# A fused convolution chain and routed feed-forward layer: x issued from a second queue, modulation weights stored once, other warm-up products, and a new order of steps

## The chip, the cores and the metric

The kernel runs on all 8 cores of one Trainium2 chip. Each core works alone on 8 of the 64 batch rows; nothing is exchanged. The metric is the device time in microseconds of the slowest core. The median of three runs before the change is 116.73 us (116.25 to 117.13).

## The reference

The input x is (64, 64, 1024): 64 samples of 64 channels and 1024 positions. The result is `x + ffn(cond(x))`.

`cond` is a chain of four modulated convolutions of width 3, with types same, upsample, same, downsample. Cut to what matters:

```python
s = style @ mw.T + mb                               # one scale per sample and input channel
weight = SCALE * w * s[:, None, :, None]
demod = lax.rsqrt(jnp.sum(weight * weight, axis=(2, 3)) + EPS)
weight = weight * demod[:, :, None, None]           # then the convolution of this type, + b
```

The up- and downsampling layers also blur with [1, 3, 3, 1] / 8. `ffn` takes a row of 1024 positions as a token: a product with `W_up` (1024 x 1024), and, for the one of 4 experts whose gate value is the largest, a low-rank product of rank 8 on top.

## The kernel before, in words

**The arithmetic.** A core holds 8 samples as 4 pairs; index `i` is the pair and `a` (0 or 1) the sample in it. The first half of a sample's chain (`conv_h`: the first layer, giving H) and the other three layers, folded into one table per sample (T, then Q, then R: `make_q`, `make_r`), meet in `conv_y`. The result Y is scaled, transposed (`turn_y`, into tB, then YT) and multiplied by the FFN weights WT in three column regions r = 0, 1, 2, which live in the banks f0B, f1B, f2B (`ffn(j, r, first, end)`: products first to end of 24). `route` on DVE chooses the expert from region 0; `turn_z` and `low_rank` add its part; `add` on DVE adds x, and SP stores the rows. From pair 1 on, each fp32 factor is split into a high and a low part, and three products stand for one.

**Pair 0** is done in plain fp32 without the split, while weights still arrive: `first_h(a)` multiplies X with `h_tab0[a]`, a table that ACT scales with s0; `first_q`, `first_r`, `first_y` follow. The edges of the sequence are computed apart for all samples (`edge_h`, `edge_u`, `edge_v`, `edge_y`).

**The start.** The scales s come from a product of the modulation weights with the condition (`modulate`); the weights lie in the tile `mod`, loaded first. `s` must be on both halves of the 128 partitions, so the 64 columns of each layer's weights are stored twice side by side, and one 128-wide product per layer gives both halves. Before `modulate` the tensor engine runs 5 products on the identity matrix, whose results nobody reads, once POOL has made that matrix; after it, 2 more (`keep_busy`). DVE then forms `s_all` and s0, ACT the tables `h_tab0`, and PE runs `first_h(0)`. `demod` is the product that gives the variances; from it follow the square root on ACT, the inverse on DVE, E3, T0, and `first_q`.

**What sets the order.** Nothing is scheduled by the compiler: each engine has one list of calls, written out by hand in program order, and waits on semaphores. An engine that waits holds back all that stands behind it in its list. All loads and stores are issued by SP in list order: mod, the first-layer table (`h_tab`), x of sample 0, the convolution weights wT, x of sample 1, the q table, the edge data (`edge_in`), a further table, and then the FFN weights and later x.

The tensor engine's list, at the place that the prediction speaks of, reads before: `first_y(0, 1)`, `make_r(1)`, `turn_y(0, 0)`, `first_y(1, 0)`, `first_y(1, 1)`, `conv_h(1, 0)`, `turn_y(0, 1)`, `conv_h(1, 1)`, `make_q(2)`, and then the first FFN products. `turn_y(0, 1)` waits for `yt_lo`, which DVE gives once it has taken sample 0's transpose out of the bank tB (`yt_out(0, 0)`), and for `y_out`, which ACT gives with `y_first(1)`.

Of the kernel before, what the change touches and what calls it, by code (L numbers as in the profile page):

```python
# [13 lines left out]
P = 128  # L14
# [6 lines left out]
def adaln_ffn_kernel(  # L21
# [37 lines left out]
    D = P  # L59
# [25 lines left out]
    with ctx:  # L85
# [10 lines left out]
        mod = sb("mod", [P, MOD_W + L * P])  # L96
        condT, mod_b, conv_b = mod[:, 0:B], mod[:, MOD_B:CONV_B], mod[:, CONV_B:E_BIAS]
        ebias, modwT = mod[:, E_BIAS:MOD_W], mod[:, MOD_W:MOD_W + L * P]
# [17 lines left out]
        warm = sb("warm", [P, 1])  # L116
# [64 lines left out]

        sP, dP = fB[0][:, 0:L * B], fB[0][:, L * B:2 * L * B]
# [13 lines left out]
        s_psum, s_ready, s0_ready = sem("s_psum"), sem("s_ready"), sem("s0_ready")  # L196
# [93 lines left out]
        def _(sp):  # L290
# [77 lines left out]
        def _(act):  # L368
            act.wait_ge(warm_ready, 1)
            nc.scalar.activation(mid[:, 0:1], warm[:], ACT.Sqrt)  # L370
# [167 lines left out]
            def h_table_hi():  # L538
                nc.scalar.activation(stat[:, HI, H_FIRST:Q_TAB, :].rearrange("p t o -> p (t o)"), h_tab32, ACT.Copy).then_inc(h_tab_hi, 1)
# [12 lines left out]
            h_table_hi()  # L552
# [4 lines left out]
            root()  # L557
            fill_t_table()
            q_table_hi()
            fill_r_table(0)  # L560
            first_t()
            fill_r_table(1)
            scale_t(1, 0)
            first_q()
            seed_v1n()
            r_table_hi()
            scale_t(1, 1)
            h_from_psum(0, 0)
            r_from_psum(0, 0)
            h_columns(0, 0)  # L570
            h_from_psum(0, 1)
            ffn_hi(0, 0)
            h_columns(0, 1)
            fill_y_table()
            split_x(1, 0)
            q_split(1, 0)
            q_split(1, 1)
            r_from_psum(0, 1)
            ffn_hi(0, 1)
            y_first(0)  # L580
            ffn_hi(1, 0)
            r_from_psum(1, 0)
            scale_t(2, 0)
            split_x(1, 1)
            yt_out(0, 0)
            ffn_hi(1, 1)
            y_first(1)
            r_from_psum(1, 1)
            scale_t(2, 1)
            yt_out(0, 1)  # L590
            ffn_hi(2, 0)
            h_from_psum(1, 0)
            ffn_hi(2, 1)
            h_columns(1, 0)
            r_split(1, 0)
            q_split(2, 0)
            h_from_psum(1, 1)
            h_columns(1, 1)
            q_split(2, 1)
            scale_t(3, 0)  # L600
            h_split(1, 0)
            h_split(1, 1)
            split_x(2, 0)
            lora_hi()
            y_from_psum(1, 0)
            split_x(2, 1)
            r_split(1, 1)
            yt_out(1, 0)
            scale_t(3, 1)
            z_out(0)  # L610
            split_x(3, 0)
            r_from_psum(2, 0)
            y_from_psum(1, 1)
            h_from_psum(2, 0)
# [3 lines left out]
            h_columns(2, 0)  # L618
            h_from_psum(2, 1)
            h_columns(2, 1)  # L620
            h_split(2, 0)
            q_split(3, 0)
            h_split(2, 1)
            q_split(3, 1)
            r_split(2, 1)
            y_from_psum(2, 0)
            h_from_psum(3, 0)
            yt_out(2, 0)
            z_out(1)
            r_from_psum(3, 0)  # L630
            h_columns(3, 0)
            y_from_psum(2, 1)
            split_x(3, 1)
            h_split(3, 0)
            r_split(3, 0)
            yt_out(2, 1)
            r_from_psum(3, 1)
# [3 lines left out]
            y_from_psum(3, 0)  # L641
# [8 lines left out]
        def _(dve):  # L650
# [290 lines left out]

            scale_s0()
# [6 lines left out]
            blur_v1()  # L949
            invert_root()  # L950
            scales_e3()
            scales_e1_e2()
            first_t()
            edge_h_scale()
            scale_t(1, 0)
            edge_biases()
            blur_v1n()
            first_q()
            q_table_lo()
            r_odd_from_psum(0, 0)  # L960
            edge_u()
            r_table_lo()
            scale_t(1, 1)
            ffn_lo(0, 0)
            edge_v()
            h_table_lo()
            edge_y()
            q_split(1, 0)
            q_split(1, 1)
            r_odd_from_psum(0, 1)  # L970
            split_x(1, 0)
            ffn_lo(0, 2)
            r_odd_from_psum(1, 0)
            ffn_lo(0, 4)
            ffn_lo(1, 0)
            ffn_lo(1, 2)
            scale_t(2, 0)
            split_x(1, 1)
            r_sums(1, 0)
            yt_out(0, 0)  # L980
            ffn_lo(0, 6)
            r_odd_from_psum(1, 1)
            scale_t(2, 1)
            r_sums(1, 1)
            yt_out(0, 1)
            ffn_lo(2, 0)
            ffn_lo(2, 2)
            ffn_lo(2, 4)
            ffn_lo(1, 4)
            h_differences(1, 0)  # L990
            h_differences(1, 1)
            r_split(1, 0)
            q_split(2, 0)
            q_split(2, 1)
            h_split(1, 0)
            ffn_lo(1, 6)
            split_x(2, 0)
            route(0)
            y_from_psum(1, 0)
# [413 lines left out]
```

## Time and profile before

| | |
|---|---|
| median of 3 runs | 116.73 us (116.25 to 117.13) |
| time of the profiled execution | 117.05 us |
| its span (slowest core, number 3) | 115.3 us; the eight cores 114.1 to 115.3 |
| PE busy | 109.4 us, 95% |
| DVE busy | 75.2 us, 65% |
| ACT busy | 60.4 us, 52% |
| chain that ended last | PE 83%, DVE 8%, DMA 5% |

The time holds 1.75 us beside the span (117.05 less 115.3). Busy time of PE counts overlapping products as one stretch, and an fp32 product shows as two records, so `x8` stands for four `matmul` calls on fp32 operands. PEld is the loading of the stationary operand, which overlaps the products. PE is near full in almost all of the span, so what counts is where it starts, at which pace it runs at first, and the few places where it waits.

### The profile page before, as it was taken

To read this page: it belongs to the slowest core of one execution; us is meant where nothing else is said; L and a number is where in the kernel's file an instruction comes from. 1 tells how busy PE (TensorE), PEld (TensorE's weight loads), DVE (VectorE), ACT (ScalarE), POOL (GpSimd) and SP (SyncE) were. 2 spreads that over 40 slices of the span, in tenths; PEclk is the share of its full clock that TensorE was granted. 3 is DMA by queue.
4 is the path that set the end of the run, shared out by engine and by line. 5 is a ranking of instruction groups with operands and counts; after the bars stand their busy time and mean duration, and the time that the engine had idled before them with its cause. 6 is when DMAs were issued, how large, how long until landed. Compare 5 with 4: busy or idle time off the path is not lost.

```text
span 115.3 us, 1937 instructions; the slowest of 8 cores (114.1 to 115.3 us)
## 1 busy us (share of the span) xinstructions
PE 109.4 (95%) x707; PEld 104.8 (91%) x707; DVE 75.2 (65%) x180; ACT 60.4 (52%) x112; POOL 3.1 (3%) x26
## 2 busy tenths in 40 slices
PE   4979999999989999999999999999999999999990
PEld 4958789999879999999999999999999999999980
DVE  3035769869999999499999956686806923503301
ACT  5055679989999993644969224735743030200000
POOL 5000100000000000000000000000000000000000
PEclk9999999999999999999999999999999999999999
DMA  3499999600434500730005600000271000056021
GB/s 94 135 273 284 334 303 343 241 15 0 128 148 121 198 6 0 212 152 0 0 6 182 182 0 0 6 0 0 87 203 77 6 0 0 0 182 182 6 114 68
DMA packets 3801, 12.35 MB, mean 107 GB/s; under 512 B 432, under 2 KB 944, under 8 KB 3792
## 3 DMA queue, kind: packets, MB, share of 16 engines
q1 hardware_dynamic: 3792, 12.23, 33.4%
q8 instruction: 6, 0.10, 0.3%
q14 instruction: 3, 0.02, 0.1%
HBM read 10.13 MB, written 2.10 MB: 106 GB/s over the span
## 4 chain that ended last, share of the span: by engine, by line
PE 83%; DVE 8%; DMA 5%; issue 2%; SPq 1%
PE f2B L1232 15%; PE f1B L1232 14%; PE f0B L1232 11%; PE yB L1205 7%; DMA X<-x_pairs 5%; PE h1B L1166 4%; PE h0B L1122 3%; PE qrB L1191 3%; PE qrB L1179 3%; PE tB L1218 3%; DVE WT L737 3%; PE h0B L1166 3%; PE h1B L1122 2%; PE h1B L1205 2%; PE h0B L1205 2%
## 5 line engine op out<-in xcount | busy, mean ns | idle before, releaser
L1232 PE MATMUL f1B<-WT,YT 128*128 128x384 f32 x96 | 18.3, 339 | 0.0
L1232 PE MATMUL f2B<-WT,YT 128*128 128x384 f32 x96 | 18.1, 338 | 0.0
L1232 PEld LDWEIGHTS f2B<-WT,YT 128*128 128x128 f32 x96 | 16.6, 188 | 0.1
L1232 PEld LDWEIGHTS f1B<-WT,YT 128*128 128x128 f32 x96 | 16.4, 188 | 0.0
L1232 PE MATMUL f0B<-WT,YT 128*128 128x292 f32 x96 | 14.0, 298 | 0.0
L1232 PEld LDWEIGHTS f0B<-WT,YT 128*128 128x128 f32 x96 | 13.3, 188 | 0.1
L1205 PE MATMUL yB<-G,RR 128*128 128x256 f32 x72 | 9.6, 282 | 0.0
L1205 PEld LDWEIGHTS yB<-G,RR 128*128 128x128 f32 x72 | 9.0, 190 | 0.0
L461 ACT ACTIVATE YT<-tB 128x512 fp32r<-128x512 f32 x8 | 4.8, 594 | 7.7 <-PE tB L1218 7.7
L732 DVE TENSOR_TENSOR YT<-tB,YT 128x512 fp32r<-128x512 f32 x8 | 5.5, 690 | 4.8 <-ACT YT L461 4.7
L726 DVE SCALAR_TENSOR_TENSOR Y<-yB,d_all,mid 128x510 f32<-128x510 f32 x6 | 4.5, 746 | 5.9 <-PE yB L1205 5.8
L466 ACT ACTIVATE zT<-tB 96x128 fp32r<-96x128 f32 x4 | 1.1, 273 | 13.1 <-PE tB L1239 13.1
L737 DVE TENSOR_TENSOR WT<-stage,WT 128x584 fp32r<-128x584 f32 (+1 forms) x8 | 6.7, 856 | 0.0
L695 DVE TENSOR_TENSOR G<-H,G 128x771 fp32r<-128x771 f32 x6 | 5.7, 956 | 1.0 <-ACT G L420 0.9
L437 ACT ACTIVATE RR<-R 128x768 fp32r<-128x768 f32 x6 | 5.1, 842 | 2.4 <-DVE R L714 2.4
L450 ACT ACTIVATE mid<-h0B,y_fix,d_all 128x512 f32<-128x512 f32 x3 | 2.3, 780 | 7.1 <-PE h0B L1205 7.1
L1191 PE MATMUL qrB<-Q,stat 128*128 128x256 f32 x45 | 6.0, 285 | 0.0
L420 ACT ACTIVATE G<-H 128x771 fp32r<-128x771 f32 x6 | 5.0, 844 | 2.0 <-DVE H L690 2.0
L719 DVE TENSOR_TENSOR RR<-R,RR 128x768 fp32r<-128x768 f32 x6 | 5.7, 952 | 0.0
L1191 PEld LDWEIGHTS qrB<-Q,stat 128*128 128x128 f32 x45 | 5.5, 188 | 0.2 <-DVE Q L685 0.2
L776 DVE TENSOR_TENSOR rows<-f0B,rows 128x256 f32<-128x256 f32 x4 | 1.7, 420 | 5.8 <-PE f0B L1249 5.8
L1218 PE MATMUL tB<-ident,Y 128*128 128x128 f32 x32 | 4.8, 273 | 0.6 <-DVE YT L732 0.6
(169 smaller groups left out, 202.1 us busy)
## 6 DMA issues: line engine op xcount, KB each, us to landing
rows<-x SPq DMA_DIRECT2D x4, 512.0 KB, 5.5
X<-x_pairs SPq DMA_DIRECT2D x3, 513.0 KB, 5.7
rows<-ffn_w SPq DMA_DIRECT2D x2, 768.0 KB, 13.8
stage<-ffn_w SPq DMA_DIRECT2D x2, 768.0 KB, 10.8
out<-rows SPq DMA_DIRECT2D x3, 512.0 KB, 4.0
stage<-ffn_w SPq DMA_DIRECT2D x2, 584.0 KB, 9.3
X<-x_pairs SPq DMA_DIRECT2D x2, 256.5 KB, 6.6
stage<-lora_b SPq DMA_DIRECT2D x1, 384.0 KB, 5.1
```

Source lines behind the costliest of these rows:

```text
L420: nc.scalar.activation(G[:, a, HI, :, 0:N + 1], h_planes(a), ACT.Copy).then_inc(h_hi, 1)
L437: nc.scalar.activation(RR[:, a, HI, :], R32[:, a, :], ACT.Copy).then_inc(r_hi, 1)
L695: nc.vector.tensor_tensor(G[:, a, LO, :, 0:N + 1], h_planes(a), G[:, a, HI, :, 0:N + 1].bitcast(F32), ALU.subtract).then_inc(h_lo, 1)
L719: nc.vector.tensor_tensor(RR[:, a, LO, :], R32[:, a, :], RR[:, a, HI, :].bitcast(F32), ALU.subtract).then_inc(r_lo, 1)
L732: nc.vector.tensor_tensor(yt[:, LO, :, :], tB[:, :].rearrange("p (c o) -> p c o", o=C), yt[:, HI, :, :].bitcast(F32), ALU.subtract).then_i ...
L737: nc.vector.tensor_tensor(ffn_part(LO, r, c0, c0 + 2), ffn_raw(r, c0, c0 + 2), ffn_part(HI, r, c0, c0 + 2).bitcast(F32), ALU.subtract).the ...
L1122: mm = pe.matmul(hB[a][:, half:half + N], h_tab0[:, a, t, :], xs[t], start=(t == 0), stop=(t == 1))
L1166: mm = pe.matmul(hB[a][:, half:half + N], stat[:, w, H_FIRST + t, :], xs[t][:, m, :], start=(n == 0 and t == 0), stop=(n == 2 and t == 1))
L1191: mm = pe.matmul(dst[:, :, C * r:C * r + 2 * C], stat[:, w, R_TAB + t, :], Q[:, :, m, :].rearrange("p a (j f c) -> p f a j c", f=2, c=C)[: ...
L1205: mm = pe.matmul(dst, RR[:, a, w, P * taps[t]:P * taps[t] + P], G[:, a, m, g, t:t + N], start=(n == 0 and t == 0), stop=(n == 2 and t == 1))
L1218: mm = pe.transpose(tB[:, P * s:P * s + P], Y[:, a, P * s:P * s + P], ident[:])
L1232: mm = pe.matmul(fB[r][:, 0:n], YT[:, j % 2, w, c, :], WT[:, m, c, n0:n0 + n], start=(k == 0), stop=(k == FP - 1))
```

## The change

The diff has five parts.

1. The two loads of pair 0's x are issued by ACT, ahead of all else on it, instead of by SP. SP's later issues move up by two.
2. The modulation weights are stored once (64 columns a layer, not 128). Each product with them is done twice, once for each half of the partitions.
3. s0 has two products of its own ahead of the others, in the bank f1B, and its own semaphore. On DVE `s_all` is still formed first, by `sum_s`, and s0 after it.
4. The warm-up products take a 128 x 128 tile of ones set by DVE in place of the identity made by POOL; 6 of them stand before `modulate`, in place of 5.
5. The lists of ACT, DVE and PE are in another order. `edge_h` stands ahead of `first_h(1)`; `make_r(1)` stands behind `turn_y(0, 1)`, `conv_h(1, 1)` and `make_q(2)` stand among the FFN products; the FFN products of each pair are dealt out otherwise.

```diff
-        mod = sb("mod", [P, MOD_W + L * P])
+        mod = sb("mod", [P, MOD_W + L * C])
-        warm = sb("warm", [P, 1])
+        warm = sb("warm", [P, P])
+        s0P = fB[1][:, 0:B]
...
             sp.dma_start(h_tab32, conv_tabs[:, 0:2, :].rearrange("p t o -> p (t o)")).then_inc(l_h_tab, 16)
-            sp.dma_start(x_cols(0, 0), x_pairs[0, :, 0, :]).then_inc(x0_landed[0], 16)
             sp.dma_start(wT[:], conv_in).then_inc(l_conv_in, 16)
-            sp.dma_start(x_cols(0, 1), x_pairs[0, :, 1, :]).then_inc(x0_landed[1], 16)
...
         def _(act):
+            for a in range(2):
+                act.dma_start(x_cols(0, a), x_pairs[0, :, a, :]).then_inc(x0_landed[a], 16)
             act.wait_ge(warm_ready, 1)
...
             def scale_s0():
+                dve.wait_ge(s0_psum, 1)
+                nc.vector.tensor_scalar(s0[:], s0P, mod_b[:, 0:1], SCALE, ALU.add, ALU.mult).then_inc(s0_ready, 1)
+
+            def sum_s():
                 dve.wait_ge(s_psum, 1)
                 link(nc.vector.tensor_tensor(s_all[:], sP.rearrange("p (i b) -> p i b", b=B),
                                              mod_b.unsqueeze(2).broadcast_to([P, L, B]), ALU.add))
-                nc.vector.tensor_scalar(s0[:], s_all[:, 0, :], SCALE, None, ALU.mult).then_inc(s0_ready, 1)
...
+            sum_s()
             scale_s0()
             scale_s23()
...
-                    pe.matmul(bank[:, 0:P], ident[:], ident[:], start=True, stop=True)
+                    pe.matmul(bank[:, 0:P], warm[:], warm[:], start=True, stop=True)
 
             def modulate():
-                pe.wait_ge(ident_ready, 1)
-                keep_busy(5)
+                pe.wait_ge(warm_ready, 1)
+                keep_busy(6)
                 pe.wait_ge(l_mod, 16)
+                for e in range(2):
+                    mm = pe.matmul(s0P[C * e:C * e + C, :], modwT[:, 0:C], condT, start=True, stop=True, skip_group_check=True)
+                mm.then_inc(s0_psum, 1)
                 for i in range(L):
-                    mm = pe.matmul(sP[:, B * i:B * i + B], modwT[:, P * i:P * i + P], condT, start=True, stop=True)
+                    for e in range(2):
+                        mm = pe.matmul(sP[C * e:C * e + C, B * i:B * i + B], modwT[:, C * i:C * i + C], condT, start=True, stop=True,
+                                       skip_group_check=True)
                 mm.then_inc(s_psum, 1)
...
             demod()
+            edge_h()
             first_h(1)
-            edge_h()
...
-            make_r(1)
+            first_y(1, 0)
             turn_y(0, 0)
-            first_y(1, 0)
             first_y(1, 1)
             conv_h(1, 0)
             turn_y(0, 1)
-            conv_h(1, 1)
-            make_q(2)
+            make_r(1)
             ffn(0, 0, 0, 6)
```

The tensor engine's list at the start, before (each row is a run of `matmul` calls; f2B<-ident is the warm-up, f0B<-mod is `modulate`, h0B<-X is `first_h(0)`, f0B<-s_sq is `demod`, tB<-xs_edge is `edge_h`):

```order
L1063 MATMUL f2B<-ident 128x128 x5
L1070 MATMUL f0B<-mod 128x8 x4
L1063 MATMUL f2B<-ident 128x128 x2
L1122 MATMUL h0B<-X,h_tab 128x256 x4
L1078 MATMUL f0B<-s_sq,w_sum 128x2x8 x2
L1122 MATMUL h1B<-X,h_tab 128x256 x4
L1086 MATMUL tB<-xs_edge,edge_in 128x80 x3
```

The same stretch of the change:

```order
L1069 MATMUL f2B<-warm 128x128 x6
L1076 MATMUL f1B<-mod 64x8 x2
L1080 MATMUL f0B<-mod 64x8 x8
L1069 MATMUL f2B<-warm 128x128 x2
L1133 MATMUL h0B<-X,h_tab 128x256 x4
L1089 MATMUL f0B<-s_sq,w_sum 128x2x8 x2
L1097 MATMUL tB<-xs_edge,edge_in 128x80 x3
L1133 MATMUL h1B<-X,h_tab 128x256 x4
```

Four 128-wide products with `mod` have become ten 64-wide ones, and `edge_h` has moved ahead of `first_h(1)`.

ACT's list around pair 0's second Y, before (YT<-tB is `yt_out`, Y<-f1B is `y_first(1)`, WT is the high part of FFN weights, R and TT the tables of pairs 1 and 2, XS the split x):

```order
L443 ACTIVATE Y<-yB,y_fix,d_all 128x510
L471 ACTIVATE WT<-rows 128x4x384
L430 ACTIVATE R<-qrB,E 64x4x64
L431 ACTIVATE R<-qrB,E 64x4x64
L387 ACTIVATE TT<-t_const,E 128x192
L382 ACTIVATE XS<-X,s 128x513
L461 ACTIVATE YT<-tB 128x8x64
L471 ACTIVATE WT<-rows 128x4x384
L443 ACTIVATE Y<-f1B,y_fix,d_all 128x510
```

and in the change:

```order
L444 ACTIVATE Y<-yB,y_fix,d_all 128x510
L383 ACTIVATE XS<-X,s 128x513
L415 ACTIVATE Q<-qrB,E 128x256
L462 ACTIVATE YT<-tB 128x8x64
L415 ACTIVATE Q<-qrB,E 128x256
L472 ACTIVATE WT<-rows 128x4x384
L444 ACTIVATE Y<-f1B,y_fix,d_all 128x510
```

Between the two Y there stand five instructions now and seven before; the R and TT steps have left this stretch.

## Rows read from the trace of the kernel before

**Rows 1.** The page, the span in 40 slices: busy tenths of PE.

```profile
PE   4979999999989999999999999999999999999990
```

**Rows 2.** Spans and mean granted clock of two cores.

```profile
core 0: 114.5 us, clock 1.000
core 3: 115.3 us, clock 1.000
```

**Rows 3.** Timeline of PE, core 3: start us, us, line, tiles, shapes, records.

```profile
1.52 2.51 PE L1063 MATMUL f2B<-ident 128*128 128x128 f32 x10 [1.52 <-POOL ident L339]
3.82 1.87 PE L1070 MATMUL f0B<-mod 128*128 128x8 f32 x8
5.54 1.20 PE L1063 MATMUL f2B<-ident 128*128 128x128 f32 x4
7.58 3.75 PE L1122 MATMUL h0B<-X,h_tab 128*128 128x256 f32 x8 [0.83 <-DMA X<-x_pairs]
...
15.16 0.92 PE L1129 MATMUL qrB<-T,hq_tab 128*128 128x192 f32 x4
```

**Rows 4.** Timeline of the other engines at the start, core 3.

```profile
0.73 0.20 POOL L337 MEMSET ident<- 128x128 f32 x1 [0.29 <-POOLq L1407]
...
1.65 0.42 SPq L301 DMA_DIRECT2D X<-x_pairs  x1
...
6.16 0.91 ACT L491 ACTIVATE h_tab<-hq_tab,s 128x256 f32<-128x256 f32 x2 [3.93 <-DVE s L828]
...
11.67 0.38 POOL L353 TENSOR_TENSOR xs_edge<-edge_in,s 64x96 f32<-64x96 f32 x1 [9.27 <-DMA edge_in<-conv_edge]
```

**Rows 5.** `first_h` on core 3, records: ns min/median/max, first and last start.

```profile
L1122 PE MATMUL h0B<-X,h_tab x8: 634/634/767, 7.6 to 10.7; 128*128 128x256 f32 x8
...
L1122 PE MATMUL h1B<-X,h_tab x8: 377/380/774, 11.8 to 14.0; 128*128 128x256 f32 x8
```

**Rows 6.** Timeline of PE on core 0: `first_q(0)`.

```profile
14.22 0.89 PE L1129 MATMUL qrB<-T,hq_tab 128*128 128x192 f32 x4
```

**Rows 7.** Page, part 6: the load of `mod`, KB, us from issue to landing.

```profile
mod<-mods SPq DMA_DIRECT2D x1, 266.0 KB, 3.0
```

**Rows 8.** Weight loads of transposes, 96 and 128 columns wide, core 3.

```profile
L1239 PEld LDWEIGHTS tB<-ident,zm x4: 124/124/127, 51.8 to 105.2; 128*96 128x96 f32 x4
...
L1218 PEld LDWEIGHTS tB<-ident,Y x4: 138/140/143, 34.0 to 34.2; 128*128 128x128 f32 x4
```

**Rows 9.** Timeline around the second `turn_y`, core 3.

```profile
23.70 0.84 ACT L414 ACTIVATE Q<-qrB,E 128x256 fp32r<-128x256 f32 x2 [0.41 <-PE qrB L1179]
...
30.92 1.47 ACT L471 ACTIVATE WT<-rows 128x1536 fp32r<-128x1536 f32 x1
...
31.65 1.79 PE L1166 MATMUL h0B<-XS,stat 128*128 128x256 f32 x12
...
32.30 0.77 ACT L443 ACTIVATE Y<-f1B,y_fix,d_all 128x510 f32<-128x510 f32 x1
...
33.16 0.69 DVE L732 TENSOR_TENSOR YT<-tB,YT 128x512 fp32r<-128x512 f32 x1
...
33.99 0.63 PE L1218 MATMUL tB<-ident,Y 128*128 128x128 f32 x4 [0.56 <-DVE YT L732]
...
34.66 0.60 ACT L461 ACTIVATE YT<-tB 128x512 fp32r<-128x512 f32 x1 [0.28 <-PE tB L1218]
```

**Rows 10.** The chain that ended last: start us, us, what.

```profile
20.20 1.73 PE yB L1150 x8
...
34.62 1.41 PE h1B L1166 x12
...
98.61 1.40 PE f2B L1232 x8
```

**Rows 11.** Timeline of `route(3)` on DVE, first and last of 7.

```profile
103.46 0.16 DVE L749 TENSOR_TENSOR lg<-f0B,mod 128x4 f32<-128x4 f32 x1 [2.68 <-PE f0B L1232]
...
104.81 0.19 DVE L766 TENSOR_TENSOR zm<-zm 128x32 fp32r<-128x32 f32 x1
```

More of the change, by code:

```diff
@@ L368, in _ @@
         def _(act):
+            for a in range(2):
+                act.dma_start(x_cols(0, a), x_pairs[0, :, a, :]).then_inc(x0_landed[a], 16)
             act.wait_ge(warm_ready, 1)
-            nc.scalar.activation(mid[:, 0:1], warm[:], ACT.Sqrt)
+            nc.scalar.activation(mid[:, 0:1], warm[:, 0:1], ACT.Sqrt)
             def seed(V, w, n, scale):
@@ L557, in _ @@
             root()
+            seed_v1n()
             fill_t_table()
+            first_t()
+            fill_r_table(0)
+            fill_r_table(1)
+            first_q()
+            h_from_psum(0, 0)
+            h_from_psum(0, 1)
+            h_columns(0, 0)
             q_table_hi()
-            fill_r_table(0)
-            first_t()
-            fill_r_table(1)
+            r_from_psum(0, 0)
             scale_t(1, 0)
-            first_q()
-            seed_v1n()
-            r_table_hi()
+            fill_y_table()
@@ L579, in _ @@
-            ffn_hi(0, 1)
-            y_first(0)
             ffn_hi(1, 0)
-            r_from_psum(1, 0)
[L583 to L587, printed above, removed]
+            y_first(1)
+            split_x(1, 1)
+            yt_out(0, 1)
+            ffn_hi(1, 1)
+            ffn_hi(2, 0)
+            r_from_psum(1, 0)
+            ffn_hi(2, 1)
+            lora_hi()
             r_from_psum(1, 1)
-            scale_t(2, 1)
@@ L607, in _ @@
-            r_split(1, 1)
+            h_from_psum(1, 1)
+            scale_t(3, 1)
+            h_columns(1, 1)
+            split_x(2, 1)
+            y_from_psum(1, 0)
+            r_split(1, 1)
+            h_split(1, 1)
             yt_out(1, 0)
-            scale_t(3, 1)
+            y_from_psum(1, 1)
             z_out(0)
-            split_x(3, 0)
+            h_from_psum(2, 0)
             r_from_psum(2, 0)
-            y_from_psum(1, 1)
-            h_from_psum(2, 0)
             r_from_psum(2, 1)
@@ L948, in _ @@
             variances()
-            blur_v1()
             invert_root()
             scales_e3()
+            blur_v1()
             scales_e1_e2()
             first_t()
+            blur_v1n()
             edge_h_scale()
-            scale_t(1, 0)
+            first_q()
             edge_biases()
-            blur_v1n()
-            first_q()
             q_table_lo()
             r_odd_from_psum(0, 0)
+            scale_t(1, 0)
             edge_u()
-            r_table_lo()
[L963 to L967, printed above, removed]
+            scale_t(1, 1)
+            edge_v()
+            ffn_lo(0, 0)
+            edge_y()
+            r_odd_from_psum(0, 1)
+            scale_t(2, 0)
+            h_table_lo()
+            r_table_lo()
+            scale_t(2, 1)
+            ffn_lo(0, 2)
+            split_x(1, 0)
+            yt_out(0, 0)
+            ffn_lo(0, 4)
             q_split(1, 0)
             q_split(1, 1)
-            r_odd_from_psum(0, 1)
-            split_x(1, 0)
-            ffn_lo(0, 2)
-            r_odd_from_psum(1, 0)
[L974 to L985, printed above, removed]
+            ffn_lo(0, 6)
+            ffn_lo(1, 0)
+            yt_out(0, 1)
+            ffn_lo(1, 2)
+            split_x(1, 1)
+            r_odd_from_psum(1, 0)
             ffn_lo(2, 0)
@@ L1036, in _ @@
             r_sums(3, 0)
+            r_odd_from_psum(3, 1)
+            r_split(3, 0)
+            yt_out(2, 1)
             add(1, 1)
-            yt_out(2, 1)
+            r_sums(3, 1)
+            y_from_psum(3, 0)
+            r_split(3, 1)
+            h_differences(3, 1)
             add(1, 2)
-            r_sums(3, 1)
-            r_split(3, 0)
-            y_from_psum(3, 0)
-            h_differences(3, 1)
             yt_out(3, 0)
+            route(2)
             h_split(3, 1)
-            r_split(3, 1)
-            route(2)
             add(2, 0)
@@ L1283, in _ @@
             ffn(0, 2, 14, 16)
[L1284 to L1286 removed]
             ffn(0, 0, 18, 24)
[L1288 to L1293 removed]
+            ffn(0, 1, 6, 12)
+            make_q(2)
+            ffn(0, 1, 12, 18)
+            conv_h(1, 1)
+            ffn(0, 1, 18, 24)
+            conv_y(1, 0)
+            conv_h(2, 0)
+            turn_y(1, 0)
+            make_r(2)
             turn_z(0)
[L1295 removed]
+            conv_y(1, 1)
             low_rank(0, 0)
             low_rank(0, 1)
[L1298 removed]
             conv_h(2, 1)
             turn_y(1, 1)
+            ffn(0, 2, 16, 18)
             ffn(0, 2, 18, 24)
             low_rank(0, 2)
+            ffn(1, 0, 0, 12)
             make_q(3)
[L1304 to L1308 removed]
             ffn(1, 0, 12, 24)
```

156 lines of the change are left out of this document (72 added, 84 removed).

## The prediction

> **What bounds the kernel now.** I read the slices of the page first: the tensor engine is at nine tenths or more from the fourth of the 40 slices to the last but one, with one dip to eight, in the slice at 32 to 35 us [rows 1]. Behind that dip the work is the same after the change but for its order, so no new order can win there; it can only lose. What is left is the head: when PE starts on real work, at what pace it runs at first, and where it waits before 34.6 us.
>
> The timeline gives two waits of note, 0.83 us for x ahead of `first_h(0)` [rows 3] and 0.56 us ahead of the second `turn_y` [rows 9]. The spread of the cores shows that a delay of the head goes through to the end: core 0 starts `first_q(0)` at 14.22 us and core 3 at 15.16, 0.94 later [rows 3, 6]; their spans are 114.5 and 115.3, 0.8 apart [rows 2]. So I reckon in microseconds of the head, one for one.
>
> The pace is the third thing. The mean granted clock of core 3 reads full [rows 2], yet the same product of X takes 634 ns in `first_h(0)` and 377 to 380 in most of `first_h(1)` [rows 5]: the products of the first 12 us run at the lower level, 1.2 GHz, the rest at 2.4. PE had been idle for 0.83 us ahead of `first_h(0)` [rows 3]. On core 3 the step up falls inside `first_h(1)` (one record there still took 774 ns).
>
> **The change, part by part.**
>
> *Start of `modulate`.* PE now starts at 1.52, when POOL has the identity, and needs 2.30 us for 5 warm-up products (1.52 to 3.82), 0.46 each [rows 3]. A memset of 128 x 128 takes 0.20 us on POOL [rows 4]; on DVE I take the same, from about 0.8, so PE starts near 1.05, and 6 products end at 3.8. The weights landed by then: issued at about 0.74, plus 3.0 us [rows 7]. Gain: nothing, the place is the same.
>
> *`modulate` itself.* Now 8 records in 1.72 us (3.82 to 5.54) [rows 3], 0.215 each, and since only 8 columns stream, that is the pace of the weight load. After the change there are 10 products, 20 records, of half the width. The price of a 64-wide load stands in no row. If it costs half, 20 records take 2.15 us; if the width does not matter, 4.3 us. The nearest row is the weight load of 96 columns, 124 ns against 140 for 128 [rows 8]: 16 ns for 32 columns, so width does count. I take 0.12 a record, near the lower end: 2.4 us, that is 3.8 to 6.2. s0's own products win nothing, since DVE first forms `s_all`, which waits for all 20 records.
>
> The Trainium skill, TensorE: Matmul & The Clock Gate, "Step-by-step: what each phase is for", says that a weight load's time scales with its column count. By that rule `modulate` would take 2.15 us and the forecast would be 0.25 us lower; the trace agrees in direction only, by the 16 ns above.
>
> *To `first_h(0)`.* From 5.54 to the end of the first `h_tab0` (6.16 plus half of the 0.91, about 6.65) is 1.1 us [rows 3, 4]; the chain has the same steps after. So the table is ready at 6.2 + 1.1 = 7.3. x is issued 0.9 us earlier (0.75 in place of 1.65) [rows 4]. The load of sample 0 was the one that PE waited for until 7.58; if it takes as long as now it lands near 6.6, and it no longer decides. `first_h(0)` starts at 7.3 in place of 7.58: gain 0.25 us. Two warm-up products (0.9 us) cover most of the 1.1 us.
>
> *The clock.* PE then runs without a gap from 6.2 in place of from 7.58, 1.4 us earlier. What that does to the step up no row shows. If the step came 1.4 us earlier too, the products in that time would take half as long, and 0.7 us would be won; if it stays, nothing. Cores 0 and 3 show what it is worth: from `first_h(0)` on core 3 to `first_q(0)` are 7.58 us, and core 0 gets to `first_q(0)` 0.94 earlier at about the same start. I take 0.35, the middle.
>
> *`edge_h` ahead of `first_h(1)`.* It waits for POOL's scaled edge data, now at 11.67 + 0.38 = 12.05 [rows 4]. Two issues of about 0.45 us (0.42 and a gap [rows 4]) fewer stand ahead of it, which puts it near 11.1. PE gets there after `first_h(0)` (3.75 us at the lower level [rows 3]) and `demod`, so behind 11.1. So it costs nothing; bounds: nothing to 0.7 us if the load is not earlier.
>
> *The second `turn_y`.* Now `conv_h(1, 0)` starts at 31.65 and takes 1.41 as its sister does [rows 10]; it is over at 33.1, but `turn_y(0, 1)` starts at 33.99 [rows 9]: 0.9 us lost, because DVE takes YT at 33.16, late in its list. After the change ACT has, from the end of `turn_y(0, 0)`: YT (0.60), one Q (0.42), WT (1.47), Y (0.77), 3.25 us, less about 0.1 for each start that overlaps the end before it [rows 9]. PE has one `first_y` (1.73) and `conv_h(1, 0)` (1.41) in the same stretch, 3.15 us [rows 10], and DVE's YT (0.69) stands right behind `split_x`. They meet: the wait is 0 to 0.2. The R and TT steps that left this stretch come later, where PE has 18 products of region 0 that don't need them. Gain 0.7; bounds 0 to 0.9.
>
> *The rest of the order.* I followed the waits of PE through pairs 1 to 3 in the changed lists, with the durations of the trace, and found one that is too short: `turn_z(2)` now stands behind 8 products, 1.40 us [rows 10], and `route` takes from 103.46 to 105.00, 1.55 us, and some tenths with its two handovers [rows 11]. Loss 0.2. Elsewhere the cover is 0.2 to 0.8 us. Bounds: 0.2 to 1.5 us, since such margins are small. The ACT issues (0.9 us) lie ahead of a table load that nobody needs before 6 us: nothing.
>
> **Sum.** 0.25 + 0.35 + 0.7 - 0.2 = 1.1 us. The profiled execution took 117.05, so its like would take 115.95; it was 0.3 above the median, as its core 3 was the late one. From the median: 115.6. I take **115.7**.
>
> **The rivals.**
>
> *The clock rises a whole stage earlier*, within `first_h(0)`. For it: PE works from 1.05 on without a gap. Against it: before it worked from 1.52 to 6.7, and stayed at the lower level [rows 3, 5]. `first_h(0)` is then up to 1.8 us shorter, of which the wait for the edge data takes back some 0.8: 1.0 us more, 114.8.
>
> *Half-wide loads cost as much as full ones* (the slower side). The place is `modulate`: 4.3 us in place of 1.72, `first_h(0)` at 3.8 + 4.3 + 1.1 = 9.2, 1.6 us later, with the work without a gap later too, at the price of some 0.25 of the clock's term. Less the 0.5 of the new order: 116.73 + 1.85 - 0.5 = 118.1. It decides from 3.15 us (0.16 a record) on, where front and order cancel. For it: twenty loads and products alternate between the halves; 0.215 was measured for full width only. Against it: the 96-wide load above [rows 8].
>
> *The new order stalls PE* by 0.7 to 1.5 us in pairs 1 to 3, in its tight places: 116.4 to 117.2, and slower than 117.9 only with more than one of them. For it: margins of 0.2 us over durations from one execution. Against it: the walk above found one only.
>
> *The weights land later*, since x shares the engines with `mod`. `mod` is half as large, about 133 KB for 266 [rows 7], and x of one sample, 128 rows of 513 numbers, is 256 KB; if x goes in between, it lands 0.6 us later: 116.3. The Trainium skill, DMA: Bandwidth & Descriptors, "Issuing engines are not separate DMA queues", says that loads issued from ACT and SP run on the same 16 engines and interleave, so that only issue time is saved; by that rule this rival is possible and x wins only its 0.9 us. No row here has loads from two queues.
>
> **Chances.** Forecast 0.45 (115.2 to 116.2); clock a stage earlier 0.2; half-wide loads 0.12; stalls 0.15; late weights 0.08. A change of under 1% (1.17 us) can't be told from none here, so faster means under 115.56. Half of the forecast's 0.45 lies below that, and all of the 0.2: 0.42. Slower: half of the loads' case and a quarter of the stalls: 0.11. The rest, 0.47, within 1%. The range 114.5 to 117.1 leaves out the slower cases and the very early clock, about 0.17.
>
> **What would show it.** `modulate` from 3.8 to 6.2, with `first_h(0)` at 7.3 and no wait for x; the record in which `first_h` falls from 634 to 377 ns, earlier than on core 3 now; `edge_h` without a wait; `turn_y(0, 1)` within 0.2 us of `conv_h(1, 0)`; `turn_z(2)` with a wait of 0.2 us; PE full behind. The prediction is wrong if `modulate` takes over 3.2 us, or if PE shows new waits behind the first FFN product that add up to over 0.7 us.

## The result and the profile after

The changed kernel is slower: 118.91 us, median of four executions (118.29 to 120.1), against 116.75 us for the kernel before in the same comparison (116.25 to 117.13). The ratio is 1.019, with a 95% interval of 1.012 to 1.026. The forecast was 115.7 us, in a range of 114.5 to 117.1: the result lies outside it and on the other side. The ratios and intervals of this document leave out executions over 1.5% above the fastest of their kernel or with one die late at a lower clock, here those of 120.1 and 118.29 us, while the medians hold them all, so a ratio can differ a little from the quotient of its medians.

The profiled execution took 120.1 us, the longest of the four. The slices of its page, to be held against [rows 1], show nothing wrong; the dip at 32 to 35 us is gone:

```profile
PE   6489999999999999999999999999999999999990
```

The spans of the cores show more (us and mean granted clock; cores 3 to 6, left out, lie at 113.0 to 114.0):

```profile
core 0: 114.0 us, clock 0.984
core 1: 113.2 us, clock 0.997
core 2: 118.2 us, clock 1.000
...
core 7: 117.7 us, clock 1.000
```

Six cores are *faster* than the 114.5 and 115.3 us of [rows 2], by about 1 us. Cores 2 and 7, one of each die, are 4 to 5 us later, and the slowest core is the time. It was no accident of this execution: each of the other three has two or three cores at 116.4 to 117.3 us, on changing cores, beside others at 113 to 115. So the question is what happens on some cores and not on others.

Timeline of PE on core 2, a late one (start us, us, line, tiles, shapes, records, idle time before it and what ended it):

```profile
5.61 0.39 PE L1076 MATMUL f1B<-mod 128*64 128x8 f32 x4 [1.63 <-DMA mod<-mods]
5.85 1.01 PE L1080 MATMUL f0B<-mod 128*64 128x8 f32 x16
6.79 1.22 PE L1069 MATMUL f2B<-warm 128*128 128x128 f32 x4
8.45 3.78 PE L1133 MATMUL h0B<-X,h_tab 128*128 128x256 f32 x8 [0.44 <-ACT h_tab L492]
12.03 0.87 PE L1089 MATMUL f0B<-s_sq,w_sum 128*128 128x16 f32 x4
12.83 1.57 PE L1097 MATMUL tB<-xs_edge,edge_in 64*128 64x80 f32 x6
14.33 3.78 PE L1133 MATMUL h1B<-X,h_tab 128*128 128x256 f32 x8
17.90 1.49 PE L1140 MATMUL qrB<-T,hq_tab 128*128 128x192 f32 x4
```

The same on core 1, a fast one:

```profile
3.91 0.39 PE L1076 MATMUL f1B<-mod 128*64 128x8 f32 x4
4.15 1.01 PE L1080 MATMUL f0B<-mod 128*64 128x8 f32 x16
...
7.22 3.40 PE L1133 MATMUL h0B<-X,h_tab 128*128 128x256 f32 x8 [0.91 <-ACT h_tab L492]
10.45 0.51 PE L1089 MATMUL f0B<-s_sq,w_sum 128*128 128x16 f32 x4
10.89 0.89 PE L1097 MATMUL tB<-xs_edge,edge_in 64*128 64x80 f32 x6
11.71 2.00 PE L1133 MATMUL h1B<-X,h_tab 128*128 128x256 f32 x8
13.55 0.83 PE L1140 MATMUL qrB<-T,hq_tab 128*128 128x192 f32 x4
```

Core 2 gets to `first_h(0)` 1.23 us later, because `mod` landed later. It gets to `first_q(0)` 4.35 us later. The other 3.1 us are pace: `first_h(0)` took 3.78 us for 3.40, `demod` 0.87 for 0.51, `edge_h` 1.57 for 0.89 and `first_h(1)` 3.78 for 2.00. `first_q(0)` behind them is slow too, 1.49 for 0.83. The records of `first_h` on core 2 (ns min/median/max, first and last start) answer to [rows 5]:

```profile
L1133 PE MATMUL h0B<-X,h_tab x8: 634/634/796, 8.5 to 11.6; 128*128 128x256 f32 x8
...
L1133 PE MATMUL h1B<-X,h_tab x8: 634/634/793, 14.3 to 17.5; 128*128 128x256 f32 x8
```

Before, `first_h(1)` ran at 377 to 380 ns a record, the higher level, but for a record or two. Here all eight run at the lower. `first_h(0)` differs too: it took 3.78 us on cores 2 and 7, all of it at the lower level, and 3.01 to 3.59 on cores 1, 3, 4, 5 and 6, where the step up fell inside it. Core 0 had the higher level already in `modulate`, and fell back within `first_h(0)` (3.33 us; granted clock 0.50 from 8 to 11 us). The mean granted clock of core 2 reads 1.000 all the same: a lower level that lasts from the start up to the first step up isn't in this column, and only a fall from the higher level is. The 15 cores with a mean of 0.956 to 0.985 in the traces of all the kernels here show 0.50 for some us of the head, and the others don't.

From `first_q(0)` to the last product cores 1, 3, 4, 5 and 6 take 96.2 to 96.4 us, core 0 takes 96.7, and the two late ones, where `first_q` still ran at the lower level, 97.0 and 97.1; all eight took 96.8 before. So the body of the kernel became faster, about as forecast, and the loss lies in the first 20 us.

### The profile page after: what moved, and what is told of

Read it like the earlier page. It is cut to its first block, busy times and chain, and to the rows that moved or that the text cites. A ratio compares the mean times of both kernels' runs of the same rounds, so it can differ in the third digit from the quotient of the medians.

```text
span 118.2 us, 1966 instructions; the slowest of 8 cores (113.0 to 118.2 us)
## 1 busy us (share of the span) xinstructions
PE 112.0 (95%) x721; PEld 107.1 (91%) x721; DVE 75.9 (64%) x180; ACT 60.4 (51%) x112; POOL 4.8 (4%) x26
## 4 chain that ended last, share of the span: by engine, by line
PE 89%; DMA 6%; DVE 2%; ACT 0%; issue 0%; SPq 0%; ACTq 0%
PE f1B L1243 14%; PE f2B L1243 13%; PE f0B L1243 11%; PE yB L1216 7%; DMA hq_tab<-conv_tabs 6%; PE qrB L1202 5%; PE h0B L1177 4%; PE h1B L1177 4%; PE h0B L1133 3%; PE h1B L1133 3%; PE tB L1229 3%; PE f1B L1161 3%; PE yB L1161 3%; PE qrB L1190 3%; PE h0B L1216 2%; PE h1B L1216 2%
## 5 line engine op out<-in xcount | busy, mean ns | idle before, releaser
L1243 PE MATMUL f2B<-WT,YT 128*128 128x384 f32 x96 | 18.8, 340 | 0.0
L359 POOL COPY Y<-y_fix 128x2 f32<-128x2 f32 x6 | 2.8, 470 | 65.7 <-PE tB L1229 65.7
L472 ACT ACTIVATE WT<-stage 128x1168 fp32r<-128x1168 f32 (+1 forms) x4 | 5.3, 1324 | 0.0
L1069 PE MATMUL f2B<-warm 128*128 128x128 f32 x16 | 4.1, 441 | 1.1 <-DVE warm L668 1.1
```

What stands on the lines that cost most here:

```text
L472: nc.scalar.activation(ffn_part(HI, r, c0, c1), ffn_raw(r, c0, c1), ACT.Copy).then_inc(wt_hi, 1)
L1243: mm = pe.matmul(fB[r][:, 0:n], YT[:, j % 2, w, c, :], WT[:, m, c, n0:n0 + n], start=(k == 0), stop=(k == FP - 1))
```

## The experiments

Two theories stood at first. **A**: x, issued from ACT's queue, shares the transfer engines with `mod` and the tables, and the late `mod` makes the late cores. **B**: `edge_h` ahead of `first_h(1)` keeps PE on small products and in waits just where its clock should rise, so that `first_h(1)` runs at the lower level. Each ratio below is to the kernel before, run beside it on the same chip (medians 117.14, 117.03 and 117.06 us in the three sets), with its 95% interval.

### x back on SP's queue, all else as changed

```diff
+            sp.dma_start(x_cols(0, 0), x_pairs[0, :, 0, :]).then_inc(x0_landed[0], 16)
             sp.dma_start(wT[:], conv_in).then_inc(l_conv_in, 16)
+            sp.dma_start(x_cols(0, 1), x_pairs[0, :, 1, :]).then_inc(x0_landed[1], 16)
...
-            for a in range(2):
-                act.dma_start(x_cols(0, a), x_pairs[0, :, a, :]).then_inc(x0_landed[a], 16)
```

> The changed kernel with pair 0's two x loads issued by SP again, at their places of before; all else as changed. Theory A (x in a second queue slows the loads of mod and h_tab; PE idles up to 1.6 us ahead of modulate, and cores with that wait keep the lower clock level a stage longer): mod is in by 4.0 to 4.4 us on every core, no core spans over 115 us, time 115.2 to 116.3. Theory B (the step up is missed on some cores because edge_h, put ahead of first_h(1), lengthens the run of small products behind demod): mod is early, but one or two cores still span 116.5 to 118, time 117.5 to 119.

Measured: 119.06 us (118.02 to 119.62), ratio 1.018 (1.011 to 1.025), as slow as the change itself. `modulate` now starts at 3.91 us on every core and `first_h(0)` at 6.4 to 6.9, so the load was cured and the time was not. Theory A falls as the cause on its own. `first_h(1)` takes 3.36 to 3.78 us on six of eight cores. PE on core 1:

```profile
6.41 1.97 PE L1133 MATMUL h0B<-X,h_tab 128*128 128x256 f32 x8 [0.89 <-ACT h_tab L492]
8.71 0.59 PE L1089 MATMUL f0B<-s_sq,w_sum 128*128 128x16 f32 x4 [0.34 <-ACT w_sum L497]
10.25 0.89 PE L1097 MATMUL tB<-xs_edge,edge_in 64*128 64x80 f32 x6 [0.95 <-POOL xs_edge L354]
11.07 3.67 PE L1133 MATMUL h1B<-X,h_tab 128*128 128x256 f32 x8
```

This core was at the higher level already in `first_h(0)` (1.97 us), and `first_h(1)` behind the thin stretch (the small products of `demod` and `edge_h`) is back at the lower (3.67). The granted clock says the same, 0.50 from 12 to 14 us. A step up that has been had can be lost again. Because `first_h(0)` is done sooner while the edge data comes no sooner (scaled at 10.20 us, at 10.33 in the change), the thin stretch holds a wait of 0.95 us that core 1 of the change did not have. That curing the load alone makes the other fault worse fits this (six cores for two in the profiled executions), but no run tests it by itself.

### `first_h(1)` ahead of `edge_h` again; x stays on ACT

```diff
             demod()
-            edge_h()
             first_h(1)
+            edge_h()
```

> The changed kernel with first_h(1) ahead of edge_h again; x stays on ACT's queue. Theory A: mod is still late on some cores (5.3 to 5.6 us) and these still span 117 to 118; time 118 to 119. Theory B: the late mod costs its own 1 to 1.5 us and no more, every core has the higher level by 13.5 us, time 115.7 to 117.

Measured: 117.71 us (116.7 to 118.99, ten executions), ratio 1.004 (0.999 to 1.008). Of the 2.2 us above the kernel before 0.6 are left, and theory B holds. In the profiled execution (116.79 us, one of the fastest of the ten) `first_h(1)` takes 1.98 us on all eight cores, and what is left is the late load. That is not all in the others: in five of the ten the slowest core has a mean granted clock of 0.971 to 0.985, so it fell back from the higher level. PE on core 1 of the profiled one:

```profile
5.99 0.39 PE L1076 MATMUL f1B<-mod 128*64 128x8 f32 x4 [2.01 <-DMA mod<-mods]
...
8.33 3.78 PE L1133 MATMUL h0B<-X,h_tab 128*128 128x256 f32 x8
...
12.59 1.98 PE L1133 MATMUL h1B<-X,h_tab 128*128 128x256 f32 x8
```

### Both undone

> The changed kernel with both edits, x on SP and first_h(1) ahead of edge_h. Both theories: no late core, spans 113.5 to 114.7 us, time 115.0 to 116.2, that is 0.5 to 1.5% faster than before. If a core still spans over 116.5, both are wrong, and the warm-up products or the half-wide modulation are next.

The two edits above together. Measured: 116.02 us (115.79 to 116.35, eight executions), ratio 0.990 (0.987 to 0.994). `modulate` starts at 3.91, `first_h(0)` at 6.25 to 7.12 and `first_h(1)` takes 1.98 us, on every core. Against the experiment before, x on ACT's queue costs 1.7 us (117.71 to 116.02), in part by way of the clock: here one execution of eight has a slowest core that fell back. The rest of the change is worth 1.0%. The executions also lie closer together (0.56 us from lowest to highest, and 1.8 in the change).

### Each suspect alone in the kernel before

The two faults were then put one by one into the kernel before. First x on ACT's queue:

```diff
-            sp.dma_start(x_cols(0, 0), x_pairs[0, :, 0, :]).then_inc(x0_landed[0], 16)
-            sp.dma_start(x_cols(0, 1), x_pairs[0, :, 1, :]).then_inc(x0_landed[1], 16)
...
+            for a in range(2):
+                act.dma_start(x_cols(0, a), x_pairs[0, :, a, :]).then_inc(x0_landed[a], 16)
```

> The kernel before with x issued from ACT's queue alone. Theory A: mod (still 266 KB) comes even later than in the change, 5 to 6.5 us on some cores, PE idles there, the step up is late on these, time 118 to 121. Theory B: modulate is later by up to 2 us, but the order around demod is the old one, so no core loses over 2 us; time 116.7 to 118.5.

Measured: 118.58 us (118.31 to 119.0), ratio 1.013 (1.007 to 1.018). `modulate` starts at 4.75 to 6.62 us, where it started at 3.82 to 4.40, and `first_q(0)` at up to 16.8. `first_h(1)` takes 1.98 to 2.44 us in the profiled execution, so the 1.4 us over the kernel before come without `first_h(1)` at the lower level. Then `edge_h` ahead of `first_h(1)`, alone:

```diff
             demod()
-            first_h(1)
             edge_h()
+            first_h(1)
```

> The kernel before with edge_h ahead of first_h(1), and nothing else. Theory B (the thin stretch of demod, the wait for the edge data and edge_h costs PE its clock level): first_h(1) runs at the lower level, 3.4 to 3.8 us in place of 2.0 to 2.6, on one core or more; first_q comes 1.5 to 3 us later there; time 118 to 120. Rival W (the wait for the edge data alone): first_h(1) starts near 13.2 to 13.9 and takes 2.0 on every core, time 117.3 to 118.

Measured: 119.46 us (118.78 to 120.58), ratio 1.023 (1.016 to 1.031): one call moved by one place costs as much as the whole change does. `first_h(1)` takes 3.40 to 3.68 us on cores 0, 1, 5 and 7 and 2.00 on the others. PE on core 1:

```profile
7.64 3.75 PE L1122 MATMUL h0B<-X,h_tab 128*128 128x256 f32 x8 [1.05 <-DMA X<-x_pairs]
11.18 0.88 PE L1078 MATMUL f0B<-s_sq,w_sum 128*128 128x16 f32 x4
12.01 1.56 PE L1086 MATMUL tB<-xs_edge,edge_in 64*128 64x80 f32 x6
13.50 3.68 PE L1122 MATMUL h1B<-X,h_tab 128*128 128x256 f32 x8
```

There is no wait between `first_h(0)` and `first_h(1)` on this core, nor on core 7, so the wait for the edge data isn't the cause: the higher level was missing there with small products alone between the two. Core 3 of the kernel before had the same start (`first_h(0)` at 7.58 us, `demod` at the lower level) and stepped up within `first_h(1)`. The small products don't always do it: cores 3 and 6, which had stepped up within `first_h(0)`, ran the same stretch without a wait and `first_h(1)` in 2.00.

### Is it the thin stretch? Fill it

If the thin stretch is the cause and not, say, the order of the buffers, plain 128-wide products put into it should hold the level. The kernel is the one with x on SP and `edge_h` first:

```diff
             first_h(0)
+            keep_busy(2)
             demod()
+            keep_busy(4)
             edge_h()
```

> x1 (x on SP, edge_h ahead of first_h(1)) with idle warm-up products of 128 columns put into the waits: 2 ahead of demod and 4 between demod and edge_h. Results are as in x1. Theory B: the level holds through the thin stretch, first_h(1) takes 2.0 us on all or nearly all cores, time 116 to 117.3 though PE has 6 products more. Rival W: nothing is won, the added products stand in the way, time 119 to 120.

Measured: 117.67 us (116.06 to 118.61, ten executions), ratio 1.000 (0.995 to 1.005); by the medians it is 0.6 us above the kernel before, where the same kernel without them was 1.9 above. `first_h(1)` takes 2.00 us on all eight cores, and in none of the ten executions is the slowest core one whose mean clock shows a fall (without the filling in at least two of four). PE on core 1, to be held against the same core above:

```profile
6.52 1.96 PE L1133 MATMUL h0B<-X,h_tab 128*128 128x256 f32 x8 [1.12 <-DMA X<-x_pairs]
8.32 0.61 PE L1069 MATMUL f2B<-warm 128*128 128x128 f32 x4
9.46 0.59 PE L1089 MATMUL f0B<-s_sq,w_sum 128*128 128x16 f32 x4 [0.53 <-ACT w_sum L497]
9.89 1.14 PE L1069 MATMUL f2B<-warm 128*128 128x128 f32 x8
10.96 0.89 PE L1097 MATMUL tB<-xs_edge,edge_in 64*128 64x80 f32 x6
11.78 2.00 PE L1133 MATMUL h1B<-X,h_tab 128*128 128x256 f32 x8
```

`first_h(1)` starts 0.71 us later than without the filling and ends 0.96 sooner. With the two runs that move `edge_h` alone, this is the evidence for B. The six products also put `first_h(1)` off, so the kernel only draws about level with the one before.

### More warm-up ahead of the late weights

The kernel is `first_h(1)` first with x on ACT; PE waits for `mod` there, so ten warm-up products can stand in place of six.

```diff
                 pe.wait_ge(warm_ready, 1)
-                keep_busy(6)
+                keep_busy(10)
```

> x2 (x on ACT, edge_h behind first_h(1)) with 10 warm-up products ahead of modulate in place of 6, so that PE is at work until 5.65 us, when mod lands on the late cores. If the late mod costs its wait only: no change against x2's 117.7, within 0.4. If the idle time ahead of modulate also delays the step up: first_h(0) is short (2 to 3 us) on late cores too and the time is 116.3 to 117.

Measured: 117.8 us (116.74 to 118.96, ten executions), ratio 1.004 (1.000 to 1.008): no gain over six (117.71). Yet `first_h(0)` is at the higher level on six of eight cores. PE on core 1 shows where that went:

```profile
7.71 2.00 PE L1133 MATMUL h0B<-X,h_tab 128*128 128x256 f32 x8 [0.48 <-ACT h_tab L492]
11.77 0.59 PE L1089 MATMUL f0B<-s_sq,w_sum 128*128 128x16 f32 x4 [2.07 <-ACT w_sum L497]
12.21 3.36 PE L1133 MATMUL h1B<-X,h_tab 128*128 128x256 f32 x8
```

A `first_h(0)` that takes 2.00 us is over before the squares of the filter weights are summed; PE waits 2.07 us, and `first_h(1)` drops back to the lower level. The page of this run is that of core 1, and its granted clock, in 40 slices, shows the fall (the 6 and the 7 stand for 11.6 to 17.4 us):

```profile
PEclk9999679999999999999999999999999999999999
```

On core 5 a wait of 1.40 us at the same place did not cost the level. In nine of the ten executions the slowest core has a mean clock of 0.971 to 0.985, so one core that fell back took what the others had won. A faster first stage pays only if what feeds the next one keeps up.

### Where the 1% comes from

The kernel before with the new head alone (half-wide `modulate`, s0's products first, warm-up products from DVE's memset; x on SP, old order), the core of it:

```diff
-                keep_busy(5)
+                keep_busy(6)
...
-                    mm = pe.matmul(sP[:, B * i:B * i + B], modwT[:, P * i:P * i + P], condT, start=True, stop=True)
+                    for e in range(2):
+                        mm = pe.matmul(sP[C * e:C * e + C, B * i:B * i + B], modwT[:, C * i:C * i + C], condT, start=True, stop=True,
+                                       skip_group_check=True)
```

> The kernel before with the half-wide modulation, s0's own products and the ones tile for 6 warm-up products, but x on SP and all three lists of steps as before. Splits x3's gain of 1.0% on before: if the head gives it, time 116.0 to 116.5; if the new order behind first_q gives it (the wait ahead of the second turn_y), time 116.7 to 117.1. I expect 116.4 where before is 117.0: about half each.

Measured: 116.68 us (115.22 to 116.96, ten executions), ratio 0.995 (0.991 to 0.999). The kernel before with the new order alone, `edge_h` behind `first_h(1)`, as in these lines of PE's list:

```diff
-            make_r(1)
+            first_y(1, 0)
             turn_y(0, 0)
-            first_y(1, 0)
```

> The kernel before with the new lists of steps alone (edge_h behind first_h(1)); loads, modulation, s0 and warm-up as before. The counterpart of x8: x3 is 1.0% faster than before and x8 0.5%, so this should be 0.4 to 0.6% faster than before, 116.4 to 116.7 where before is 117.0, with the wait ahead of the second turn_y gone and first_q where it was.

Measured: 116.49 us (115.87 to 117.06, ten executions), ratio 0.995 (0.992 to 0.999). Half a per cent each, small but clear of 1 in both intervals, and 1.0% together, as measured with both faults undone.

### Mending the order's tight places, and a better kernel

With both faults undone, cores 4 and 5 had a wait late in the kernel. Waits of PE on core 4 from 88 us on, and the timeline there:

```profile
PE tB L1229 <- DVE Y L728: 0.9, 1, 0.9
```

```profile
92.36 0.42 DVE L778 TENSOR_TENSOR rows<-f0B,rows 128x256 f32<-128x256 f32 x1 [4.34 <-issue]
92.71 0.74 DVE L728 SCALAR_TENSOR_TENSOR Y<-yB,d_all,mid 128x510 f32<-128x510 f32 x1
93.50 0.66 PE L1229 MATMUL tB<-ident,Y 128*128 128x128 f32 x4 [0.92 <-DVE Y L728]
```

DVE stood 4.34 us ahead of an addition (L778, `add(2, 0)`) although `turn_y(3, 1)` needed the Y behind it. The trace doesn't name what it waited for; the load of its rows of x fits, as that load needs a buffer that `add(1, 2)` frees. So `add(1, 2)` went forward in DVE's list, and `turn_z(2)` behind four more products on PE:

```diff
             add(1, 1)
+            add(1, 2)
             r_sums(3, 1)
...
-            add(1, 2)
...
             ffn(2, 2, 0, 8)
-            turn_z(2)
             ffn(2, 2, 8, 12)
-            low_rank(2, 0)
+            turn_z(2)
             ffn(2, 2, 12, 14)
             ffn(2, 2, 14, 16)
+            low_rank(2, 0)
```

> x3 with two places of the list mended. On DVE add(1, 2) stands right behind add(1, 1), so that SP can load the next x rows some 3 us earlier; on cores 4 and 5 of x3 add(2, 0) waited for these rows and held back y_from_psum(3, 1), and PE stood 0.9 us ahead of turn_y(3, 1). On PE turn_z(2) stands behind 4 more products. If the readings are right: no wait of PE ahead of turn_y(3, 1) on any core, the wait of 0.2 us ahead of turn_z(2) gone, time 0.2 to 0.5 us below x3's 116.0. If the late rows came from something else, the 0.9 us stay on some cores.

Measured: 115.71 us (114.54 to 116.16), ratio 0.987 (0.981 to 0.994). Both waits are gone on every core, which bears the reading out; what that is worth in time isn't clear of the noise, as 0.987 and the 0.990 of both faults undone overlap in their intervals. Cores 0 and 7 still start `first_q(0)` at 14.7 and 14.9 us, since `first_h(1)` takes 2.72 and 2.92 us there, part of it at the lower level. Next, s0 ahead of the sum of all layers on DVE:

```diff
-            sum_s()
             scale_s0()
+            sum_s()
```

> x9 with scale_s0 ahead of sum_s on DVE, so that s0 waits for its own two products alone and not for all ten. h_tab0 should be ready 0.6 to 1.0 us earlier; x, which lands at 6.2 to 7.1, then decides when first_h(0) starts. Expected: first_h(0) earlier by 0 to 0.3 us, time equal to x9 within 0.3.

Measured: 115.75 us (114.49 to 116.05), ratio 0.987 (0.981 to 0.993): no difference. Last, products in the two idle places between `modulate` and `demod`, in the kernel two steps back:

```diff
             modulate()
-            keep_busy(2)
+            keep_busy(4)
             first_h(0)
+            keep_busy(2)
             demod()
```

> x9 with 4 warm-up products behind modulate in place of 2 and 2 more ahead of demod, both where PE otherwise waits for x and for the weights' sums. If work without a gap brings the step up earlier: more cores have first_h(0) in 2.0 us and the slowest is 0.3 to 0.8 us faster than in x9. If not, the added products cost 0 to 0.9 us on cores whose x is early: time up to 0.6 above x9.

Measured: **114.92 us** (114.80 to 115.04), ratio 0.982 (0.979 to 0.985). It beats the kernel before by 1.8%, and by the two ratios the changed one by 3.6%; its four executions agree to 0.24 us. Against the kernel without the filling the gain is 0.8 us by the medians, but the two intervals still overlap, and which of the two places counts isn't told apart. `first_h(0)` is at the higher level (1.97 us) on six of eight cores, and `first_h(1)` takes 1.98 us on all. PE on core 0:

```profile
6.49 1.97 PE L1133 MATMUL h0B<-X,h_tab 128*128 128x256 f32 x8 [0.51 <-DMA X<-x_pairs]
8.29 0.61 PE L1069 MATMUL f2B<-warm 128*128 128x128 f32 x4
9.84 0.59 PE L1089 MATMUL f0B<-s_sq,w_sum 128*128 128x16 f32 x4 [0.94 <-ACT w_sum L497]
10.28 1.98 PE L1133 MATMUL h1B<-X,h_tab 128*128 128x256 f32 x8
```

The two products behind `first_h(0)` (four records) stand in time that PE would have waited anyway, and the wait of 0.94 us behind them did not cost the level here, as the 2.07 us did in the kernel with ten warm-up products.

## Why the prediction was wrong

**The step that failed: `edge_h` ahead of `first_h(1)`, "costs nothing".** I priced only the wait: would the edge data be there? It was, on seven of eight cores: POOL's scaling ends at 10.2 to 11.9 us, around the 11.1 reckoned, and only core 6 waits for it, 0.7 us. What I left out is what PE does in that stretch. Behind `first_h(0)` now stand `demod` and `edge_h`, 16- and 80-column products, where the 256-column products of `first_h(1)` had followed. Some cores in each execution then run the next 3.8 us of work at the lower level. Alone it costs 2.3% (2.4 us by the medians), against my bounds of nothing to 0.7. The term of the clock had the same gap: I took 0.35 us of gain because PE was without a gap from 6.2 us, and reckoned only in gaps. [rows 5] already showed `first_h(1)` at the edge of the step up (one record of 774 ns), so moving work between it and `first_h(0)` was a bet on the clock that deserved a rival of its own, with the price of `first_h(1)` at the lower level: 3.75 - 2.0 = 1.75 us.

**The start of `modulate`, forecast at 3.8.** It started at 3.91 to 5.61 us. The rival with late weights happened on nearly all cores, and beside the first cause: it had a chance of 0.08 and a price of 0.6 us. The loads on core 2 (KB, us from issue to landing), where [rows 7] had 266 KB in 3.0:

```profile
X<-x_pairs ACTq DMA_DIRECT2D x2, 256.5 KB, 6.2
...
mod<-mods SPq DMA_DIRECT2D x1, 138.0 KB, 4.8
```

Half the bytes took longer, 3.0 to 4.8 us over the cores (3.9 on core 3, that of [rows 7]). With x on SP the same load took 2.1 to 2.9 us (the kernel with both undone). What x on ACT's queue costs in time is 1.4 us in the kernel before and 1.7 with `edge_h` back. I had the sign right and the size too small by a factor of 2.3 to 2.8. One reason stands in the trace: the tables behind `mod` came late too, as on core 1, where `mod` was in time yet ACT waited for the table to land:

```profile
6.66 0.91 ACT L492 ACTIVATE h_tab<-hq_tab,s 128x256 f32<-128x256 f32 x2 [3.50 <-DMA hq_tab<-conv_tabs]
```

So `first_h(0)` waited 0.91 us for `h_tab` and started at 7.22, where it started at 6.25 on that core with both faults undone. The other reason is argued: I counted one sample of x ahead of `mod` and not both, and no run moves one alone. The Trainium skill, DMA: Bandwidth & Descriptors, "Issuing engines are not separate DMA queues", says that such loads interleave on the same engines and that only issue time is saved; the runs agree, as the landing of `mod` shows, and x's 0.9 us earlier issue brought nothing.

**`modulate` itself** was mis-sized: forecast 2.4 us, measured 1.2 (5.61 to 6.79 on core 2), 20 records that start 0.06 us apart. By the rule of the Trainium skill, TensorE: Matmul & The Clock Gate, "Step-by-step: what each phase is for", that a load's time scales with its columns, it would have been 2.15, an estimate; the trace agrees in direction and gives about half of that. The rival on the slower side, that half-wide loads cost as much as full ones, is refuted. The 1.2 us won against the forecast (0.5 against the kernel before) did not reach the time, as the late `mod` ate it; with x on SP it is part of the head's 0.5%.

**`first_h(0)` at 7.3**: it started at 6.70 to 7.79 on seven cores and at 8.45 on core 2. This looks right but holds two errors that cancel, `modulate` shorter and `mod` later. The rival in which the clock rises within `first_h(0)` came true in part: on five cores the step fell inside it, but late (3.01 to 3.59 us, where all at the lower level is 3.78), and core 0 had it before and lost it. In full, with `first_h(0)` in 1.97 to 2.00 us, it came on some cores of later kernels: on two with x on SP and on six each with ten warm-up products and in the last one.

**The second `turn_y`** was right. PE on core 1 of the change, where [rows 9] show a wait of 0.56 us:

```profile
28.41 1.79 PE L1177 MATMUL h0B<-XS,stat 128*128 128x256 f32 x12
30.19 0.66 PE L1229 MATMUL tB<-ident,Y 128*128 128x128 f32 x4
```

**`turn_z(2)`** was right too: it waits 0.2 us on all cores. The waits of PE on core 4 (us in total, times, longest):

```profile
PE tB L1250 <- DVE zm L768: 0.2, 1, 0.2
```

The net of the two was forecast at 0.5 us. Measured from `first_q(0)` to the end it is 0.4 to 0.6 (96.8 to 96.2 to 96.4), and the order alone gives 0.5%. My walk missed one place: the addition ahead of `turn_y(3, 1)` costs 0.9 us on those cores where x's rows come late against PE. It shows in no core of the change, and with both faults undone on cores 4 and 5 but not on three others that reached `first_q(0)` as early (12.46 to 12.84 us, for 12.67 and 12.96), so an early head isn't all that it takes.

**The sum against a maximum.** The terms were reckoned for a typical core, and for six of the eight the forecast's 1.1 us of gain is what came, in part by luck, as `modulate` was shorter and `mod` later than reckoned: their last product starts at 110.15 us on average, for 111.26 over all cores before. But the time is that of the slowest of eight, and a fault that strikes a core now and then strikes the time nearly always. One sum beside it is off: half of 0.12 and a quarter of 0.15 make a chance of 0.10 for slower, not 0.11.

**What stays open.** The runs show that the thin stretch loses the level and that 128-column products in it keep it. They do not show what in it counts: with x on SP it was lost over waits (core 1), in the kernel before with `edge_h` first it did not come though there was no wait, and core 1 of the change kept it over the same products. That the two late cores of the change are those whose `first_h(0)` saw no step up fits, but core 6 with x on SP had none either (3.75 us) and ran `first_h(1)` in 2.00, as did core 4 of the kernel before with `edge_h` first (3.78 us). Nor is it shown what sets one core apart from another in the same execution.

## What to carry to other kernels

Before you move small products to an earlier place, look at the records of the next large ones: if they are the first at the higher clock level, the move puts that step at stake, and its price is the whole next stage at the lower level. A load that is issued earlier on another queue takes its share from the loads that are needed first, and here it cost more than its own earlier start could give. On eight cores, read every core of the profile, as a fault on two of them is the time.

## What the runs showed of the hardware

- Half-wide weight loads with 8-column products, alternating between the two halves of the columns, took 0.06 us a record at the lower level, where full-wide ones took 0.215: far below half. The runs don't tell the width and the alternation apart.
- The step up of PE's clock can be lost again within the head: 377 to 454 ns a record in `first_h(0)` and 634 to 680 in `first_h(1)`, 3 us later, on core 1 with x on SP.
- The granted clock shows a fall from the higher level and not a lower level held from the start: core 2 of the change reads 1.00 throughout, with 634 ns records up to 17.5 us, and core 1 with x on SP reads 0.50 from 12 to 14 us for the same records.
- Two loads of 256 KB, issued from a second queue at 0.74 us, moved the landing of the first 138 KB load from 2.1 to 2.9 us after its issue to 3.0 to 4.8, by another amount on each core.
